# Attention and FFN block on one core: x in four loads, Q, K and V of groups 1 and 2 at other quarters

### Which function is being tuned?

```python
Q = heads(layernorm(x) @ w_q.T + b_q); K = heads(ctx @ w_k.T + b_k); V = heads(ctx @ w_v.T + b_v)
attn = softmax(Q @ K.T / sqrt(16))
x = x + concat(attn @ V) @ w_o.T + b_o
h = square(relu(layernorm(x) @ W_fc.T))           # 1024 wide
y = h @ W_proj.T
# five steps of a threshold unit: mem = 0.9*mem + y - reset; count how often mem > 1
x = x + count / 5
```

### What was edited?

x comes in four loads, with w_v ahead of the second; the third is issued after group 0's restacking copies, and w_fc and the fourth after group 1's K copies. Projections and their follow-up steps take an offset of their own for the first three groups (LEAD_...): Q of group 1 comes five quarters earlier, K three, V four, and so on; V of group 0 comes two quarters earlier, and the context split and its steps move by one. V's two later steps (second and third part) move one quarter later for the groups without a lead. Statistics, deviations, the ones in K and the splits of w_v and w_fc get other quarters, and on GpSimd the low part of the probabilities stands ahead of the split of the maxima.

```diff
--- before.py
+++ after.py
@@ -91,18 +91,22 @@
     T_S1, T_MAX, T_MSPLIT, T_MT = -8, -7, -4, -3
     T_ST, T_PLO, T_PV, T_OEV, T_OT, T_OP = 0, 1, 2, 6, 7, 8
 
-    T_NORM1, T_CTX, T_XT = -20, -17, -18
+    T_NORM1, T_CTX, T_XT = -20, -18, -18
     T_QK = [-13, -14]
     T_V, T_XB = -10, -1
+
+    LEAD_NORM1, LEAD_XT, LEAD_CTX, LEAD_V = [0, 2, 2], [0, 2, 2], [0, 1, 2], [2, 4, 2]
+    LEAD_QK = [[0, 5, 2], [0, 3, 2]]
     T_DEV2, T_NORM2, T_XT2 = 13, 14, 16
     T_G = [18, 20, 22, 24]
     T_H = [21, 23, 25, 27]
     T_Y, T_LIF, T_FIN = 27, [29, 30, 31, 32, 33], 34
 
 
-    T_STATS1, T_DEV1, T_ONES, T_WO = [-17, -11, -10, -9], [-15, -8], [-10, -6], -2
-    STATS1 = [(GB, 2 * GB), (2 * GB, B // 2), (B // 2, B - GB), (B - GB, B)]
-    T_FC = 4
+    T_STATS1, T_DEV1, T_ONES, T_WV, T_WO = [-17, -8, 1, 3], [-15, -7, 4], [-6, 3], -16, -2
+    STATS1 = [(GB, 2 * GB), (2 * GB, B // 2), (B // 2, B - 2 * GB), (B - 2 * GB, B)]
+    DEV1 = [(GB, 2 * GB), (2 * GB, B // 2), (B // 2, B)]
+    T_FC = 0
 
     PLO_DVE = (0, 2)
 
@@ -119,6 +123,13 @@
 
     def group_at(u, start):
         return at(u, start, GQ, G)
+
+    def lead_at(u, start, lead):
+
+        for g in range(G):
+            if u == start + GQ * g - (lead[g] if g < len(lead) else 0):
+                return g
+        return None
 
     def batch_at(u, start):
         return at(u, start, NQ, B)
@@ -211,7 +222,7 @@
             return p_mm[:, GT * m:GT * (m + 1)]
 
 
-        x_in = [sem("x_in_first"), sem("x_in_half"), sem("x_in_rest")]
+        x_in = [sem("x_in_first"), sem("x_in_second"), sem("x_in_half"), sem("x_in_rest")]
         ctx_in, w_in = sem("ctx_in"), {n: sem(f"w_in_{n}") for n, _, _ in w_sizes}
         bias_qk_in, bias_v_in, bias_o_in = sem("bias_qk_in"), sem("bias_v_in"), sem("bias_o_in")
         w_hi_done = {n: sem(f"w_hi_{n}") for n, _, _ in w_sizes[0:5]}
@@ -269,16 +280,15 @@
             load_w("k", wk_t)
             load_w("q", wq_t)
             sp.dma_start(bias_qk[:, :], qk_bias).then_inc(bias_qk_in, 16)
-            load_x(GB, B // 2, x_in[1])
             load_w("v", wv_t)
+            load_x(GB, 2 * GB, x_in[1])
             sp.dma_start(bias_v[:, :], b_v.partition_broadcast(P)).then_inc(bias_v_in, 16)
             sp.dma_start(bias_o[:, :], b_o.partition_broadcast(P)).then_inc(bias_o_in, 16)
-            load_x(B // 2, B, x_in[2])
 
             for u in QUARTERS:
                 for kind in range(KINDS):
 
-                    g = group_at(u, T_QK[kind] + 2)
+                    g = lead_at(u, T_QK[kind] + 2, LEAD_QK[kind])
                     if g is not None:
                         if g == QKB - 1:
 
@@ -298,13 +308,17 @@
                                     sp.dma_start(dst.rearrange("d (h m) t -> d h (m t)", m=C),
                                                  parts[:, kind, part, :, :].rearrange("p m t -> p (m t)"))\
                                         .then_inc(stacked[kind], 16)
-                g = group_at(u, T_CTX + 2)
+                g = lead_at(u, T_CTX + 2, LEAD_CTX)
                 if g is not None and g + 1 < G:
                     load_ctx(g + 1)
                 if u == T_QK[0] + 2:
 
+                    load_x(2 * GB, B // 2, x_in[2])
                     load_w("o", wo_t)
+                if u == T_QK[1] + 2 + GQ - LEAD_QK[1][1]:
+
                     load_w("fc", wfc_t)
+                    load_x(B // 2, B, x_in[3])
                     load_w("proj", wproj_t)
                 g = group_at(u, T_FIN)
                 if g is not None:
@@ -363,6 +377,12 @@
             pool.wait_ge(aggr1_done, GB)
             deviation(0, 0, GB, dev1_done)
             for u in QUARTERS:
+                i = quarter_at(u, T_PLO)
+                if i is not None and not plo_on_dve(i):
+
+                    pool.wait_ge(exp_done, i + 1)
+                    nc.gpsimd.tensor_tensor(prob_lo[:, i % PB, :], prob[:, i % PB, :], prob_hi[:, i % PB, :],
+                                            ALU.subtract).then_inc(plo_pool_done, 1)
                 n = batch_at(u, T_MSPLIT)
                 if n is not None:
 
@@ -376,13 +396,7 @@
                     msplit_tick(nc.gpsimd.tensor_scalar(m_parts[:, 1, :], m_rest[:, :], 1.0, None, ALU.mult))
                     nc.gpsimd.tensor_tensor(m_parts[:, 2, :], m_rest[:, :], m_parts[:, 1, :],
                                             ALU.subtract).then_inc(msplit_done, 1)
-                i = quarter_at(u, T_PLO)
-                if i is not None and not plo_on_dve(i):
-
-                    pool.wait_ge(exp_done, i + 1)
-                    nc.gpsimd.tensor_tensor(prob_lo[:, i % PB, :], prob[:, i % PB, :], prob_hi[:, i % PB, :],
-                                            ALU.subtract).then_inc(plo_pool_done, 1)
-                g = group_at(u, T_CTX + 1)
+                g = lead_at(u, T_CTX + 1, LEAD_CTX)
                 if g is not None:
                     pool.wait_ge(ctx_hi_done, g + 1)
                     if g:
...
@@ -420,16 +434,14 @@
                                                 parts[:, kind, 1, :, :], ALU.subtract).then_inc(qk_c[kind], 1)
                 if u == T_ONES[0]:
 
-                    ones_of_k(1, (qk_c[0], 1))
+                    ones_of_k(1, (dev1_done, 3))
                 if u == T_ONES[1]:
 
-                    ones_of_k(2, (v_c, 1))
-                if u == T_DEV1[0]:
-                    pool.wait_ge(aggr1_done, 2 * GB)
-                    deviation(0, GB, 2 * GB, dev1_done)
-                if u == T_DEV1[1]:
-                    pool.wait_ge(aggr1_done, B)
-                    deviation(0, 2 * GB, B, dev1_done)
+                    ones_of_k(2, (qk_c[0], 3))
+                for i in range(len(DEV1)):
+                    if u == T_DEV1[i]:
+                        pool.wait_ge(aggr1_done, DEV1[i][1])
+                        deviation(0, DEV1[i][0], DEV1[i][1], dev1_done)
                 g = group_at(u, T_DEV2)
                 if g is not None:
                     pool.wait_ge(aggr2_done, GB * (g + 1))
...
@@ -549,9 +561,9 @@
                     g, k = divmod(n, GB)
                     act.dma_start(Q[ROWS:ROWS_M, g % QKB, :, S * k:S * (k + 1)], m_rows[:, n % 2, :])\
                        .then_inc(mrow_in, 16)
-                g = group_at(u, T_NORM1)
-                if g is not None:
-                    act.wait_ge(dev1_done, min(g, 2) + 1)
+                g = lead_at(u, T_NORM1, LEAD_NORM1)
+                if g is not None:
+                    act.wait_ge(dev1_done, (1, 2, 3, 3, 4)[min(g, 4)])
                     if g:
                         act.wait_ge(xt_done, g)
                     for k in range(GB):
@@ -569,7 +581,7 @@
                     split_hi("fc", u - T_FC)
                 if u == T_NORM1:
                     split_hi("q", 0)
-                if u == T_QK[0]:
+                if u == T_WV:
                     split_hi("v", 0)
 
         @block.vector
...
@@ -708,12 +720,10 @@
                     nc.vector.bn_aggr(mean_var[:, 1, n, :], stats[:, 1, n, :]).then_inc(aggr2_done, 1)
                 for i in range(len(STATS1)):
                     if u == T_STATS1[i]:
-                        dve.wait_ge(x_in[1 if i < 2 else 2], 16)
+                        dve.wait_ge(x_in[min(i, 2) + 1], 16)
                         statistics(*STATS1[i])
-                        if i == 0:
-                            aggregate(GB, 2 * GB)
-                        if i == len(STATS1) - 1:
-                            aggregate(2 * GB, B)
+                        if i != 2:
+                            aggregate(*DEV1[min(i, 2)])
                 n = batch_at(u, T_OEV)
                 if n is not None:
                     dve.wait_ge(inv_done, n + 1)
@@ -721,7 +731,7 @@
                     nc.vector.tensor_tensor(att_heads, att_heads, inv_heads.unsqueeze(3).to_broadcast([P, 2, HB, DH]),
                                             ALU.mult).then_inc(att_done, 1)
                 count_spikes(u)
-                if u == T_QK[0] + 1:
+                if u == T_WV:
                     split_lo("v", 0)
                 if u == T_WO + 1:
                     split_lo("o", 0)
...
```

More of the change, by code:

```diff
@@ L392, in _ @@
                                             ALU.subtract).then_inc(ctx_lo_done, 1)
-                g = group_at(u, T_V + 2)
+                g = lead_at(u, T_V + 3, LEAD_V)
                 if g is not None:
@@ L398, in _ @@
                     nc.gpsimd.tensor_tensor(rest, rest, V[:, g % VB, :, :, 0:DH], ALU.subtract).then_inc(v_r2, 1)
-                g = group_at(u, T_V + 4)
+                g = lead_at(u, T_V + 5, LEAD_V)
                 if g is not None:
@@ L478, in _ @@
                 for kind in range(KINDS):
-                    g = group_at(u, T_QK[kind] + 1)
+                    g = lead_at(u, T_QK[kind] + 1, LEAD_QK[kind])
                     if g is not None:
@@ L483, in _ @@
                 rest = v_rest[:, :, :].rearrange("p k (h d) -> p k h d", h=H)
-                g = group_at(u, T_V + 1)
```

(13 more changed lines are left out.)

### What did one profiled run look like?

How to read it: one execution, slowest core, us unless ns; L and a number is a source line. 1 busy time by engine, 2 the same in 40 slices (tenths; PEclk the granted TensorE clock), 3 DMA queues, 4 the chain that set the end, 5 groups by cost and what they waited for, 6 DMA issues and landing times.

```text
span 282.6 us, 5921 instructions
## 1 busy us (share of the span) xinstructions
PE 238.0 (84%) x2216; PEld 216.7 (77%) x2216; DVE 193.4 (68%) x353; ACT 150.4 (53%) x297; POOL 143.1 (51%) x215
## 2 busy tenths in 40 slices
PE   6653775776588879999999999999989999999990
PEld 6543664665477768999989898989879889999980
DVE  2792256587639767585989698969887876654505
ACT  4640334555454566757575748565654655545430
POOL 7459066294747728581938393747636533102000
PEclk9955556867957999999999999999999999999998
DMA  6999523232135032213311440044010010010111
GB/s 199 319 212 327 152 78 92 68 87 78 39 93 135 30 84 77 78 43 93 100 34 41 130 134 2 21 115 133 2 39 4 2 39 2 1 39 0 37 39 37
DMA packets 23949, 22.87 MB, mean 81 GB/s; under 512 B 2929, under 2 KB 23665, under 8 KB 23921
## 3 DMA queue, kind: packets, MB, share of 16 engines
q1 hardware_dynamic: 23104, 22.29, 28.2%
q10 hardware_dynamic: 816, 0.20, 0.3%
HBM read 7.60 MB, written 2.10 MB: 34 GB/s over the span
## 4 chain that ended last, share of the span: by engine, by line
PE 56%; DVE 21%; issue 6%; POOL 6%; SPq 4%; DMA 3%; ACT 2%; ACTq 1%; POOLq 0%; DVEq 0%
PE p_y L807 14%; PE p_mm L742 6%; DVE row_max L650 5%; PE p_mm L743 5%; PE p_mm L744 5%; PE p_s L878 4%; PE p_g L742 4%; SPq L298 4%; PE p_g L743 4%; PE p_g L744 4%; DMA Q<-parts 3%; DVE spikes L610 3%; PE p_st L771 3%; DVE prob L701 3%; DVE qk_rest L675 2%
## 5 line engine op out<-in xcount | busy, mean ns | idle before, releaser
L650 DVE TENSOR_REDUCE row_max<-p_s 128x4 f32<-128x512 f32 x64 | 43.8, 684 | 36.0 <-PE p_s L878 35.7
L807 PE MATMUL p_y<-w_proj_raw,h_act 128*128 128x256 f32 x256 | 61.6, 384 | 0.0
L462 ACT ACTIVATE prob<-p_st 128x512 f32<-128x512 f32 x64 | 38.2, 596 | 24.1 <-PE p_st L771 18.6
L807 PEld LDWEIGHTS p_y<-w_proj_raw,h_act 128*128 128x128 f32 x256 | 46.2, 190 | 5.0
L878 PE MATMUL p_s<-K,Q 96*128 96x128 bf16 x256 | 28.9, 243 | 14.9 <-DMA Q<-parts 9.0
L373 POOL TENSOR_SCALAR m_rest<-row_max 128x16 f32<-128x16 f32 x16 | 4.1, 253 | 71.4 <-DVE row_max L650 71.4
L742 PE MATMUL p_g<-x_hi,w_fc_hi 128*128 128x256 f32 x128 | 39.3, 307 | 0.0
L383 POOL TENSOR_TENSOR prob<-prob 128x512 f16<-128x512 f32 x32 | 35.7, 1116 | 5.9 <-ACT prob L462 5.9
L743 PE MATMUL p_g<-x_lo,w_fc_hi 128*128 128x256 f32 x128 | 36.1, 282 | 0.0
L744 PE MATMUL p_g<-x_hi,w_fc_lo 128*128 128x256 f32 x128 | 36.1, 282 | 0.0
L878 PEld LDWEIGHTS p_s<-K,Q 96*128 96x128 bf16 x256 | 18.9, 108 | 21.2 <-DMA Q<-parts 9.6
(11 more groups left out here) (101 smaller groups left out, 590.5 us busy)
## 6 DMA issues: line engine op xcount, KB each, us to landing
K<-parts SPq DMA_DIRECT2D x48, 128.0 KB, 2.4
Q<-parts SPq DMA_DIRECT2D x48, 128.0 KB, 2.5
ctx_raw<-ctx_t SPq DMA_DIRECT2D x8, 256.0 KB, 2.6
out<-X SPq DMA_DIRECT2D x8, 256.0 KB, 2.1
X<-x SPq DMA_DIRECT2D x1, 1024.0 KB, 10.6
w_fc_raw<-wfc_t SPq DMA_DIRECT2D x1, 1024.0 KB, 8.5
w_proj_raw<-wproj_t SPq DMA_DIRECT2D x1, 1024.0 KB, 10.8
X<-x SPq DMA_DIRECT2D x1, 768.0 KB, 6.6
```

What stands on the lines that cost most here:

```text
L462: nc.scalar.activation(prob[:, i % PB, :], p_st[:, :], ACT.Exp, scale=SCALE).then_inc(exp_done, 1)
L650: nc.vector.tensor_reduce(row_max[:, n % 3, HQ * q:HQ * (q + 1)], p_s[:, :, :], AX.X, ALU.max).then_inc(max_done, 1)
L807: last = nc.tensor.matmul(p_y[:, k, :], h_act[:, buf, j, toks], W_raw["proj"][:, 2 * i + j, :], start=2 * i + j == 0 and k == 0, stop=2 * ...
```

### How long did it take before?

| | |
|---|---|
| time, median of 3 runs | 282.07 us (281.31 to 282.83) |
| the profiled execution | 284.43 us, span 282.6 us, mean granted TensorE clock 0.899 |
| PE busy | 238.0 us, 84% |
| DVE, ACT, POOL busy | 193.4, 150.4, 143.1 us |
| chain that ended last, by engine | PE 56%, DVE 21%, issue 6%, POOL 6%, SPq 4%, DMA 3% |

### What was expected?

The prediction took TensorE to bound the middle, so only gaps at the start could give time: -3.3 - 6.5 + 2 - 1 is -8.8 us, so about 273.5 us, range 267.5 to 280.

### Faster or slower?

Run time went up by 2.3%.

| | before | after |
|---|---|---|
| time, median | 282.45 us (281.31 to 282.92) | 288.69 us (287.44 to 289.95) |
| ratio after to before | | 1.023, 95% interval 1.0183 to 1.0276 |
| profiled execution, span | 284.43, 282.6 us | 288.80, 287.0 us |
| granted TensorE clock, mean | 0.899 | 0.889 |
| PE, DVE, ACT, POOL busy | 238.0, 193.4, 150.4, 143.1 us | 240.9, 199.5, 151.7, 141.8 us |

The kernel became 6.5 us slower (0.023 of 282). The profiled execution of before lies 2 us above its median, so the two spans differ by only 4.4 us.

What follows compares the result with a forecast made beforehand.

Steps and rivals of the forecast that it cites:

- The first copies: Group 0's restacking of Q and K at the start: fewer competing x loads, 3 to 3.5 us less before the first scores.
- TensorE does those projections while it would wait for the first copies.: Start: group 1's Q and K projections fill TensorE's wait for group 0's restacking; part of the about 6.5 us saving.
- The second gap, minus 6.5 us: Group 1's restacking: with Q and K projected earlier, issues and landing fall under group 0's row maxima, saving about 6.5 us.
- The further 1 us for group 2's lead: Group 2's projections, two quarters ahead, were to give perhaps 1 us.
- Plus 2 us for displaced work: Freed time partly refilled by group 1's V and splits, fc splits and score/row-maximum ping-pong: 2 us taken off the gain.
- The change leaves that work as it is.: Middle of the kernel, 120 to 240 us: TensorE busy 116.49 of 120 us, work unchanged, so only the start gives time.
- The way to the other side: Group 1's projections and VectorE's wait push first scores to 30 us, fc splits delay exponentials: 284.5 us; slower had chance 0.08.

### Why was the prediction wrong?

I forecast 273.5 us and measured 288.7. The main cause of the slowdown is twofold, and each part was measured alone. The leads, which put projections of groups 0 to 2 at earlier quarters, cost 5.5 us by the ratios: without them the kernel took 282.3 us. The traces show two ways in which they cost: group 1's K projection stands ahead of the first scores, and the loads of w_fc, x and w_proj are issued some 12 us later, into the way of the first copy of row maxima. How the 5.5 us divide between these is not shown. The statistics of x, with their loads, were moved out of VectorE's idle time into its busiest, which cost 4.6 us: with them back early the kernel took 284.1 us. With both undone it took 280.6 us, 9.5 us less by the ratios. So the two add up to about 9.5 us, and the rest of the change gains 3.0: +6.5 us in all.

**The first copies.** I expected the end of group 0's copies of Q and K 3 to 3.5 us earlier, since fewer loads compete. The mechanism was right: the last copy took 2.52 us instead of 6.68. But it was issued at 19.83 us instead of 18.06, because ScalarE now normalises group 1 (13.07 us) before it makes Q's second part. The end came 2.4 us earlier.

**"TensorE does those projections while it would wait for the first copies."** This is the step that failed. Of group 1's Q and K only Q was projected in that gap (18.2 to 21.1 us). The changed kernel's waits between 17 and 32 us say why K was not:

```profile
ACT parts L538 <- DMA Q<-parts: 3.9, 1, 3.9
...
PE p_mm L752 <- DVE qk_rest L687: 3.3, 1, 3.3
```

`parts` has one buffer. ScalarE can't write group 1's first part of Q before group 0's copies have read it; VectorE's rest waits for ScalarE; K's projection needs the PSUM tile that both of them read. So K of group 1 started at 24.4 us, 2 us after the first copies had landed, and stood in front of the first scores in the fixed order. First scores at 26.49 us instead of 24.78, first row maximum at 30.2 instead of 25.43. With K behind the first scores (its lead one quarter instead of three, the loads of w_fc, x and w_proj later with it) the first scores came at 23.2 us and the first row maximum at 26.9, and the time was 286.5 us, 3.0 us less by the ratios. In that kernel's trace, though, the second product still started at 45.3 us, held by the copy of the maxima's rows.

**The second gap, minus 6.5 us.** This term stood for the wait of group 1's scores for their copies, and that wait did vanish. In its place came the copy of the maxima's rows (4.90 us, behind three loads of 1 MB issued 6.5 to 7.7 us ahead of it), for which TensorE waited 3.0 us, and K of group 2, whose lead of two quarters puts its projection, 2.7 us at the lower clock, right in front of group 1's first scores. The ninth row maximum, group 1's first, started at 49.10 us instead of 45.91. From the first row maximum to the ninth it took 18.9 us instead of 20.5, so 1.6 of the 6.5 us were won. The further 1 us for group 2's lead was not measured alone. I looked at the wait that ended last, and not at what would end next.

**Plus 2 us for displaced work.** The sum allowed 2 us for V of group 1, the splits of w_fc and the alternation of scores and row maxima, and put the statistics of x at nothing. Before the change VectorE did them in the gap in front of the first row maximum; its timeline of before:

```profile
14.54 1.40 DVE L595 BATCH_NORM_STATS2 stats<-X 128x6 f32<-128x256 f32 x4
16.15 2.06 DVE L595 BATCH_NORM_STATS2 stats<-X 128x6 f32<-128x256 f32 x6 [0.21 <-DMA X<-x]
...
19.73 0.74 DVE L595 BATCH_NORM_STATS2 stats<-X 128x6 f32<-128x256 f32 x2
20.51 0.90 DVE L600 BATCH_NORM_AGGREGATE mean_var<-stats 128x2 f32<-128x6 f32 x12
25.43 0.69 DVE L650 TENSOR_REDUCE row_max<-p_s 128x4 f32<-128x512 f32 x1 [4.01 <-PE p_s L878]
```

It still waited 4 us after them, so they cost nothing. After the change four stand before the first row maximum (with them left out it started no earlier, at 30.26 us against 30.18, its first copies having landed 0.9 us later), and eight between 51 and 59 us, together with three of the four w_fc splits. Windows of 51 to 61 us, changed kernel:

```profile
51.00:61.00 10.00, 7.17 (x65) 6.20 (x63) 9.97 (x26) 5.96 (x13) 6.20 (x5) 0.74 0.59 159
```

and before:

```profile
51.00:61.00 10.00, 6.54 (x81) 5.65 (x79) 7.40 (x14) 6.56 (x14) 5.11 (x8) 0.84 0.26 69
```

VectorE is busy 9.97 us of 10 against 7.40. With the twelve late statistics left out the kernel took 286.1 us, about 3.0 us less by the ratios, so their work seems the larger part of this cost (the intervals of the two ratios just touch).

**"The change leaves that work as it is."** I took it that the steady part could not change. From the 31st row maximum to the last it took 109.0 us instead of 107.4, and 107.4 again with the order on GpSimd, the V steps and the context split put back. All five other kernels, which keep the new order, took 109.0 for it. So 1.6 us are the price of the new order. The kernel with the steady part put back was as a whole no faster (289.1 us), its start being slower for a reason that stays open.

**The clock.** TensorE's granted clock from 25 to 45 us was 0.50, against 0.59 before, and 0.76 against 0.86 from 63 to 120. In the first of these stretches TensorE was busy 9.96 us of 20, against 13.24 before. At 1.2 instead of 2.4 GHz its work takes longer: the twelve matmuls of a K projection, in the kernel before, start within 1.4 us at the higher level (8.19 to 9.59 us) and within 2.5 us at the lower (26.54 to 29.03). The Trainium skill, "TensorE: Matmul & The Clock Gate", section "HAM oscillation — how this bites in real kernels", describes this: waits of the array drop it to the lower clock, and the work behind each starts slow. The trace agrees, with 0.50 in a stretch where TensorE was busy 9.96 us of 20. From 63 to 120 us it was 0.94 without the leads and 0.85 with x and its statistics early, so the clock is part of both costs above; no run here separates it from the waits.

**The way to the other side** that I named had group 1's projections and VectorE's wait for the later x push the first scores to 30 us. In part this happened: the scores started at 26.49 us and the row maximum at 30.2, behind group 1's K and four statistics; but x had landed, and VectorE did not wait for it. I gave slower 8 in 100, and this way 284.5 us; the collision at group 1's start and the full VectorE came on top.

### What carries over to other kernels?

Work that is moved ahead into a gap must be followed through every buffer that it writes: if one buffer in its chain is still held by what the gap waits for, it lands behind the gap and in front of the critical work. Before moving cheap work later, see whether it now runs in idle time: there it cost nothing, and in the stretch that it joined 4.1 us of it cost about 3.0. Two costs of a change can hide a gain; undo each alone and both together before judging the parts.

### What did the runs show of the hardware?

VectorE's subtraction of 128x512 (f16 from f32 and bf16) took 936 ns on average before, 1167 after the change and 958 with GpSimd's order and the V and context steps put back; GpSimd does the same subtraction for every other quarter. In the changed kernel single ones took 1.44 and 1.65 us and others 0.74. Its neighbours on VectorE (the row maximum of 128x512 at 684 and 683 ns) did not change. The timelines show the two engines in each other's way. In the changed kernel 19 of VectorE's 32 subtractions took 1.1 us or more, and each of them had at least 0.5 us of a GpSimd TENSOR_TENSOR of 128x512 beside it; the six with none beside them took 0.74 to 0.75 us. Before the change ten took 1.1 us or more. VectorE's subtraction overlapped GpSimd's in 19 cases of 32, before in 5. A few that overlapped still took 0.74 us, and which engine has to wait is not shown.

The small copy of the maxima's rows (12 KB) took 4.9 us in the chain where 3 MB of loads had been issued 6.5 to 7.7 us ahead of it, though it goes through ScalarE's own queue. With K of group 1 behind the first scores, the loads were issued 3.4 to 4.6 us ahead of it and it took 6.82 us. In the kernel without the leads, with the loads issued 14 to 15 us ahead, the product that reads it started 3.4 us after the issue, so there it took at most that. The Trainium skill, "Trainium Kernel Development and Optimization", section "Key Constraints", says that DMAs issued from the queues of SyncE, ScalarE and GpSimd all run on the same 16 DMA engines and interleave; the trace agrees, with 4.9 us for 12 KB beside those loads.
